# Router in two parts in a new order, the long convolution's first transform inside the combining stage, and an earlier second qkv product

### What is the reference?

```python
# level 0: linear attention, 16 heads of 8
q = softmax(heads(x @ Wq.T + bq)); k = softmax(heads(x @ Wk.T + bk)); v = heads(x @ Wv.T + bv)
# level 2: 16 heads of 64, no softmax
kv = einsum('bshd,bshe->bhde', k, v); out = (q @ kv * scale) @ W_o.T
# level 3: mixture of 8 experts, the best 2 of each token, 80 slots per expert and sequence
expert_weights = softmax(x @ gate_w.T); _, selected = top_k(expert_weights, 2)
count = cumsum(one_hot(selected), axis=1)          # position of a token in its expert's slots
dispatch = einsum('bsm,bsec->ebcm', x, dispatch_mask)
expert_out = (silu(dispatch @ w1) * (dispatch @ w3)) @ w2
final = einsum('ebcm,bsec->bsm', expert_out, combine_mask)
# level 4: long convolution by a Fourier transform
u = x @ Win.T + bin_;  y = irfft(rfft(u) * rfft(k)) + u * Dp;  out = y @ Wout.T + bout
```

### What does the change do?

Level 0: TensorE issues `qkv_product(1)` in front of `x_transpose(0, 1)`; the latter no longer waits for the projection's bias, which has a semaphore of its own; ScalarE's first exponential stands before its second `xT_out`.

Levels 2 and 3: `heads_out`, the layer norms, transposes and router products of chunks 0 and 1 move into the loop over sequences, VectorE's statistics between the kernel terms. The selection is done for tiles 0 to 7, and later for 8 to 15, behind six dispatch masks. ScalarE takes both halves of every gathered block, in one instruction each. Of the 14 products of `keep_clock` in this stretch three are left, at other places.

Levels 3 and 4: the transposes and projections of chunks 0 and 1 and the first transform stand between the combining products, in the two banks 0 and 1 for the first half; VectorE's spectral products stand between the layer norms of level 3.

Of the removed lines the diff shows the short pieces only; the rest stands in the kernel above. `router_exp(half)` and `top_two(half)` hold the instructions of the old selection for eight tiles.

```diff
+        def comb_bank(t):
+
+            return 0 if t <= HT // 2 else 2 * (t % 2)
+
+        def spectrum_bank(hb, k):
+            return 6 if k else 4 * hb
...
+            def spectra_sum(hb, k):
+                bs = slice(4 * hb, 4 * hb + 4)
+                pool.wait_ge(s_prod, 6 * hb + 2 * k + 2)
+                terms = prod_set(6 * hb + 2 * k)
+                g.tensor_tensor(yf[:, 2 * k:2 * k + 2, bs, :].rearrange("p s b c -> p s (b c)"),
+                                terms[:, :, 0, :], terms[:, :, 1, :], ALU.add).then_inc(s_yf, 1)
 
             pool.wait_ge(s_four, 48)
...
+            ln_rstd(3, 0)
+            ln_rstd(3, 1)
+            add_bias(4, 0, 2)
+            ln_rstd(3, 2)
+            add_bias(4, 1, 2)
+            ln_rstd(3, 3)
+            spectra_sum(0, 0)
+            spectra_sum(0, 1)
+            add_bias(4, 2, 2)
+            spectra_sum(0, 2)
+            add_bias(4, 3, 2)
+            for k in range(3):
+                spectra_sum(1, k)
...
             for s in range(BATCH + 5):
-                if s + 1 < NC:
-                    xT_out(0, s + 1)
                 if s < BATCH:
                     act.wait_ge(s_qsub, s + 1)
                     e = qkv[:, 2 * s:2 * s + 2, 0:256]
                     a.activation(e, e, ACT.Exp).then_inc(s_qexp, 1)
...
             for b in range(BATCH):
                 if b + 1 < BATCH:
                     gram_keys_out(b + 1)
+                if b == 5:
+                    xT_out(3, 0)
+                if b == 7:
+                    xT_out(3, 1)
                 head_products_out(b)
                 if 1 <= b + 1 < NC:
                     kernel_exp(b + 1)
+                if b == 4:
+                    ln_apply(2, 0)
+                if b == 6:
+                    ln_apply(2, 1)
                 if b >= 2 and b % 2 == 0:
                     l1M_out(b // 2 - 1)
+            router_exp(0)
             l1M_out(NC - 1)
...
+            ln_apply(2, 2)
+            ln_apply(2, 3)
+            xT_out(3, 2)
+            xT_out(3, 3)
...
+            def tokens_out(b):
+                act.wait_ge(s_xdp, 2 * b + 2)
+                bank = 4 + 2 * (b % 2)
+                a.activation(xd[:, :, b, :].rearrange("p (k e) s -> p k e s", k=2),
+                             ps[:, bank:bank + 2, 0:HALF_SLOTS].rearrange("p k (e s) -> p k e s", s=CAP),
                              ACT.Copy).then_inc(s_xda, 1)
...
+
+            tokens_out(0)
+            act.wait_ge(s_kfp, 1)
+            a.activation(kf, ps[:, 6:8, :].rearrange("p k (m c) -> p (k m) c", c=P), ACT.Copy).then_inc(s_kf, 1)
+            combT_out(0)
+            combT_out(1)
+            router_exp(1)
+            tokens_out(1)
+            combT_out(2)
+            combT_out(3)
+            tokens_out(2)
+            for b in range(3, BATCH):
+                tokens_out(b)
+                combT_out(2 * b - 2)
+                combT_out(2 * b - 1)
...
+            def router_max(half):
+                dve.wait_ge(s_lg, half + 1)
+                mx, lgs = half_of(half, r_mx, r_lg)
+                lg = ps[:, logits_bank(half), 0:HT * EXPERTS].rearrange("p (t e) -> p t e", e=EXPERTS)
+                link(v.tensor_reduce(mx, lg, AX.X, ALU.max))
+                v.tensor_tensor(lgs, lg, wide(mx), ALU.subtract).then_inc(s_lsub, 1)
...
+            def positions(half):
+                mask, pos = half_of(half, r_mask, r_pos)
+                dve.wait_ge(s_mask, half + 1)
+                dve.wait_ge(s_cnt, half + 1)
+                counted = ps[:, counts_bank(half), 0:HT * EXPERTS].rearrange("p (two b e) -> p b two e", two=2, e=EXPERTS)
+                v.tensor_tensor(pair(pos), counted, pair(mask), ALU.mult).then_inc(s_pos, 1)
...
+            for q in range(28):
+                kernel_terms(q)
+            ln_stats(2, 0)
+            for q in range(28, 45):
+                kernel_terms(q)
+            ln_stats(2, 1)
+            for q in range(45, NSTATE):
+                kernel_terms(q)
+            dve.wait_ge(s_kacc, 2 * NSTATE)
+            v.tensor_scalar(kT[:, 0, 0:1], kT[:, 0, 0:1], cols[:, 18:19], None, ALU.add).then_inc(s_kacc, 1)
+            router_max(0)
+            top_two(0)
+            ln_stats(2, 2)
             dve.wait_ge(s_kps, 1)
             v.tensor_copy(ktok, ps[:, 7, 0:2 * P].rearrange("p (i c) -> p i c", c=P)).then_inc(s_kt, 1)
...
+            ln_stats(2, 3)
+            positions(0)
+            dispatch(0)
+            dispatch(1)
+            dve.wait_ge(s_rstd, rstd_at(2, NC - 1) + 1)
+            normalise(x_tok, mv, rstd, (NT - 2, NT - 1)).then_inc(s_xtok, 1)
+            for t in range(2, HT - 2):
+                dispatch(t)
+            router_max(1)
+            top_two(1)
+            for t in (HT - 2, HT - 1):
+                dispatch(t)
+            positions(1)
+            for t in range(HT, NT):
...
+            def spectra_product(hb, k):
+                um, km = ((0, 0), (0, 2), (0, 4), (0, 6), (2, 0), (2, 2))[k]
+                dve.wait_ge(s_uf, 2 * hb + k // 4 + 1)
+                dve.wait_ge(s_kf, 1)
+                bank = spectrum_bank(hb, um // 2)
+                v.tensor_tensor(carve(A, 1024 * (6 * hb + k), 2, 4, P),
+                                ps[:, bank:bank + 2, :].rearrange("p m (b c) -> p m b c", c=P),
+                                kf[:, km:km + 2, :].unsqueeze(2).broadcast_to([P, 2, 4, P]),
+                                ALU.mult).then_inc(s_prod, 1)
+
+            dve.wait_ge(s_hd, 80)
+            ln_stats(3, 0)
+            ln_apply(3, 0)
+            ln_stats(3, 1)
             v.tensor_reduce(cols[:, 24:25], bw, AX.X, ALU.add, apply_absolute_value=True).then_inc(s_bsum, 1)
...
+            ln_apply(3, 1)
+            u_out(0)
+            ln_stats(3, 2)
+            u_out(1)
+            ln_apply(3, 2)
+            spectra_product(0, 0)
+            spectra_product(0, 1)
+            ln_stats(3, 3)
+            spectra_product(0, 2)
+            ln_apply(3, 3)
+            spectra_product(0, 3)
+            u_out(2)
+            spectra_product(0, 4)
+            u_out(3)
+            spectra_product(0, 5)
+            for k in range(6):
+                spectra_product(1, k)
...
-                    pe.wait_ge(s_x[c], 32 if c == 1 else 16)
+                    pe.wait_ge(s_x[c], 16)
...
+                if s == 0:
+                    qkv_product(1)
...
-                if s + 1 < BATCH:
+                if 0 < s < BATCH - 1:
...
+            gram_keys(0)
+            for b in range(BATCH):
+                if b + 1 < BATCH:
+                    gram_keys(b + 1)
+                if b == 3:
+                    heads_out(0)
+                if b == 5:
+                    x_transpose(3, 0)
+                    heads_out(1)
+                head_products(b)
+                if b == 5:
+                    router(0)
+                if b >= 2 and b % 2 == 0:
+                    sum_heads(b // 2 - 1)
+                if b == 6:
+                    x_transpose(3, 1)
             router(1)
-            router(2)
-            router(3)
+            sum_heads(BATCH // GB - 1)
+            heads_out(2)
+            heads_out(3)
...
+            keep_clock(1, 5)
+            counts(0)
+            ssm_spectrum()
+            keep_clock(1, 5)
...
+            x_transpose(3, 2)
+            gather(0)
+            x_transpose(3, 3)
+            router(2)
+            router(3)
+            comb_transpose(0)
+            pe.wait_ge(s_kf, 1)
+            gather(1)
+            pe.wait_ge(s_xda, 1)
+            keep_clock(1, 4)
+            comb_transpose(1)
+            gather(2)
+            counts(1)
+            for b in range(3, BATCH):
                 gather(b)
-                if b:
-                    comb_transpose(b - 1)
+                comb_transpose(b - 1)
...
+            def transform(hb, k):
                 pe.wait_ge(s_us, 2 * hb + 2)
...
+                if k:
+                    pe.wait_ge(s_prod, 6) if hb else pe.wait_ge(s_eo, BATCH)
+                for m, f in enumerate((0, 2)):
+                    mm = te.matmul(ps[:, spectrum_bank(hb, k) + m, :], four[:, 0, P * f:P * (f + 1)],
+                                   upair[:, 4 * hb:4 * hb + 4, k, :], start=True, stop=True)
+                mm.then_inc(s_uf, 1)
+
+            out_transpose(0)
+            for b in range(BATCH):
+                if b + 1 < BATCH:
+                    out_transpose(b + 1)
+                if b == 6:
+                    u_in(1)
+                pe.wait_ge(s_eo, b + 1)
+                for t in (2 * b, 2 * b + 1):
+                    for k in range(ST):
+                        mm = te.matmul(ps[:, t // CT, P * (t % CT):P * (t % CT + 1)], combT[:, t, P * k:P * (k + 1)],
+                                       eo[:, b, k, :], start=(k == 0), stop=(k == ST - 1))
+                    if t == 11:
+                        mm.then_inc(s_out, 1)
+                    if t == 10:
+                        x_transpose(4, 1)
```

(117 more changed lines are left out.)

104 lines of the change are left out of this document (10 added, 94 removed).

### What does the profiler show before the change?

One profiled execution on the slowest core, in us unless ns is written; L12 is line 12 of the kernel. 1 busy time (PEld: TensorE's weight loads), 2 busy tenths in 40 slices (PEclk: granted clock), 3 DMA queues, 4 the chain that ended last, 5 costly groups with the idle time before them and its releaser, 6 DMA issues.

```text
span 501.0 us, 7398 instructions
## 1 busy us (share of the span) xinstructions
PE 455.4 (91%) x2559; PEld 324.1 (65%) x2559; DVE 310.7 (62%) x834; ACT 214.1 (43%) x427; POOL 200.4 (40%) x236
## 2 busy tenths in 40 slices
PE   6788899899989799999999989989889989999893
PEld 4457578667766577666666659848556645667672
DVE  1597815289854785333333313579786989977785
ACT  1224642694434156333333332200574872463435
POOL 3497498100031589000000001277671325875523
PEclk9899999999999999999999999999999999999998
DMA  6930000400000000022222100000000000000002
GB/s 128 281 84 1 2 1 1 122 2 1 1 1 0 1 1 1 1 62 60 65 68 70 40 2 1 1 0 2 1 1 0 1 1 0 2 0 2 1 1 84
DMA packets 24813, 13.71 MB, mean 27 GB/s; under 512 B 7100, under 2 KB 24392, under 8 KB 24776
## 3 DMA queue, kind: packets, MB, share of 16 engines
q1 hardware_dynamic: 24776, 13.24, 9.9%
HBM read 12.18 MB, written 1.05 MB: 26 GB/s over the span
## 4 chain that ended last, share of the span: by engine, by line
PE 63%; DVE 16%; ACT 6%; POOL 6%; issue 5%; DMA 2%; SPq 1%; ACTq 0%; POOLq 0%; DVEq 0%
PE ps L1870 7%; PE ps L1840 5%; PE ps L1874 5%; PE ps L1899 4%; PE ps L1723 3%; DVE arena_b L1406 3%; PE ps L1684 3%; PE ps L1677 3%; PE ps L1741 3%; PE ps L1731 3%; PE ps L1817 2%; PE ps L1563 2%; DVE arena_a L1341 2%; PE ps L2064 2%; DMA bias_tok<-in_L_attn_bp 2%
## 5 line engine op out<-in xcount | busy, mean ns | idle before, releaser
L589 POOL TENSOR_SCALAR rstd<-mv 128x4 f32<-128x4 f32 x32 | 7.8, 242 | 196.7 <-DVE mv L1145 195.9
L1321 DVE TENSOR_TENSOR arena_a<-ps,arena_b 128x320 f32<-128x320 f32 (+1 forms) x64 | 31.4, 491 | 64.2 <-PE ps L1874 53.3
L917 ACT ACTIVATE arena_b<-ps 128x320 f32<-128x320 f32 (+1 forms) x64 | 27.9, 436 | 58.8 <-PE ps L1870 58.7
L1870 PE MATMUL ps<-arena_b,arena_a 128*128 128x320 f32 x128 | 46.2, 444 | 1.8 <-DVE arena_a L1321 1.0
L1140 DVE TENSOR_TENSOR x_tok<-ps,x_tok 128x512 f32<-128x512 f32 x20 | 13.6, 681 | 43.6 <-PE ps L1899 20.1
L592 POOL TENSOR_TENSOR rstd<-rstd,mhalf 128x4 f32<-128x4 f32 x32 | 34.5, 1080 | 2.7
L656 POOL TENSOR_TENSOR arena_a<-arena_a 128x640 f32<-128x640 f32 x16 | 27.4, 1747 | 17.3 <-DVE arena_a L1294 12.7
L1874 PE MATMUL ps<-arena_b,arena_a 128*128 128x320 f32 x96 | 33.7, 432 | 0.0
L1870 PEld LDWEIGHTS ps<-arena_b,arena_a 128*128 128x128 f32 x128 | 22.8, 189 | 16.5 <-issue 7.4
L1245 DVE SCALAR_TENSOR_TENSOR arena_a<-arena_a 128x128 f32<-128x128 f32 x126 | 33.2, 350 | 0.0
L1150 DVE TENSOR_SCALAR x_tok<-x_tok,mv,rstd 128x128 f32<-128x128 f32 x76 | 24.2, 381 | 10.2 <-POOL rstd L592 9.6
(11 more groups left out here) (290 smaller groups left out, 1073.5 us busy)
## 6 DMA issues: line engine op xcount, KB each, us to landing
arena_a<-in_L_ffn_w SPq DMA_DIRECT2D x16, 192.0 KB, 2.8
arena_a<-in_L_ffn_w SPq DMA_DIRECT2D x8, 224.0 KB, 2.4
x_tok<-in_L_attn_x SPq DMA_DIRECT2D x4, 256.0 KB, 6.8
arena_a<-in_L_ffn_w SPq DMA_DIRECT2D x32, 32.0 KB, 2.5
out<-x_tok SPq DMA_DIRECT2D x4, 256.0 KB, 2.3
arena_a<-in_L_ffn_w SPq DMA_DIRECT2D x2, 256.0 KB, 6.8
arena_a<-in_L_attn_W_q SPq DMA_DIRECT2D x1, 512.0 KB, 5.3
arena_a<-in_L_attn_W_k SPq DMA_DIRECT2D x1, 512.0 KB, 6.6
```

What stands on the lines that cost most here:

```text
L917: a.activation(esil[dst, n % 2, :], ps[src, 4 + n % 2, 0:HALF_SLOTS], ACT.Silu).then_inc(s_sil, 1)
L1321: v.tensor_tensor(eh[r, e % 2, j, HALF_SLOTS * hb:HALF_SLOTS * (hb + 1)], ps[r, (6 if full else 4) + m % 2, 0:HALF_SLOTS], esil[r, m % 2, ...
L1870: te.matmul(ps[:, 4 + n % 2, 0:HALF_SLOTS], ew13[e % 2][:, at:at + P], rhs, start=True, stop=True).then_inc(s_eh1, 1)
```

### How fast was the old version?

| | before |
|---|---|
| time, median of 3 runs | 501.95 us (501.55 to 502.79) |
| the profiled execution: its own time, its span | 502.75 us, 501.0 us |
| mean granted TensorE clock | 0.993 |
| busy: PE, DVE, ACT, POOL | 455.4, 310.7, 214.1, 200.4 us |
| share of the chain that ended last: PE, DVE, ACT, POOL | 63%, 16%, 6%, 6% |
| the chain reaches the experts' first Silu (L917) at | 199.70 us |
| the first combining product (L1899), the end of the last | 299.31 us, 320.71 us |

### Faster or slower?

Faster: a run takes 2.3% less time than it did.

| | before | after |
|---|---|---|
| time, median | 502.10 us (501.55 to 502.79) | 490.49 us (488.12 to 492.10) |
| ratio, 95% interval | 1 | 0.9772 (0.9747 to 0.9797) |
| the profiled execution: its own time, its span | 502.75, 501.0 us | 491.02, 489.3 us |
| mean granted TensorE clock | 0.993 | 0.986 |

The kernel is 11.6 us faster; 486 us had been forecast. The two spans are cut at six moments that both traces have, and the lengths are differences of those moments.

The account below looks back on a forecast made before the run. The prediction took the chain of waits as the bound, with three stretches of it changed and the expert products left as they are. Terms of 3.5 + 8 + 4.3 = 15.8 us gave 486 us, range 480.5 to 492.5 us.

Parts of the forecast that it names:

- the largest term: Router: selecting half of the tokens beside the last head products was forecast to gain 8 us.
- The first layer: Second qkv product directly behind the first, evacuated at about 12.1 us, 4.3 us earlier; 3.5 us of it survive.
- The router: Half the tokens selected beside the last head products; GpSimd starts at 156 us, 9.5 us earlier; 8 us are left.
- ScalarE's extra work: Router: extra layer norms on ScalarE delay some head products, part of the reduction from 9.5 to 8 us.
- the gap of the second selection: Router: 5 us of VectorE open a gap that four masks hide only in part; with head-product delays, 8 us left.
- The long convolution: Two spectral products and half of the projections done inside the combining; last spectral product at about 340.4 us: 4.3 us gained.
- The first half: Long convolution: with the work put inside the combining, TensorE finishes the combining about 3.6 us later.
- The second half: Long convolution: VectorE nevertheless reaches the last spectral product at about 340.4 us, a gain of 4.3 us.
- the forecast's end mark: Long convolution: VectorE's last product, forecast at about 340.4 us, where the 4.3 us gain was counted.
- its strongest way to the other side: Router: clock falls to 1.2 GHz, 33 us of TensorE work doubles for half the stretch, 504 us; slower had chance 0.04.

Follow-up runs that it names:

- the clock kept up: The changed kernel with three more clock-keeping products ahead of the last transpose of level 4: 489.14 us, ratio 0.9758.

### Why the prediction came out as it did

The main cause of the measured 11.6 us is the router's selection in two parts together with the order that makes it possible. The router part alone, on the kernel before, took 490.2 us against 501.3 us. With the selection in one piece again (behind the last norm, with the router products of the last two chunks ahead of it and eight more keep-clock products) and all else as changed, the kernel took 498.9 us against 490.5 us, so 8.4 us hang on the halving, of 10.7 us in all on that chip; in the traces, from the first product of level 2 to the experts' first Silu, it is 8.7 of 11.5 us, and the move of two chunks' norms and router products into the loop gives the other 2.8 us. The forecast of 486 us had the direction and the largest term, and its range (480.5 to 492.5 us) held the time; of its three terms one was too small, one too large and one had the wrong sign.

**The first layer, 3.5 us forecast, 2.0 us in the trace of the changed kernel.** The mechanism was right: the second qkv product no longer waits behind a transpose that waited for a bias. The size was not: the forecast took 4.3 us off the 16.45 us at which VectorE evacuated that product in one profile of the kernel before, and these 16.45 us held a fall of the clock. The granted clock was 0.50 from 13 to 16 us there, the transpose took 1.12 us and the product 2.65 us; in the kernel with the old first layer and the new router the same two took 0.66 and 1.46 us, and the evacuation was at 14.38 us. From the timeline of the kernel before:

```profile
12.86 1.12 PE L1563 MATMUL ps<-ident,x_tok 128*128 128x128 f32 x4 [2.34 <-DMA bias_tok<-in_L_attn_bp]
13.77 2.65 PE L1598 MATMUL ps<-wT,xT 128*128 128x384 f32 x4
```

In the new order the evacuation was at 11.69 us in a second profile of the changed kernel and at 12.29 us in that of the kernel without the convolution's part, about as forecast (12.1 us). So the order is worth 2.1 to 2.7 us there, and 1.5 to 2.0 us of it are left at the first product of level 2 (92.31 and 91.88 us against 93.84 us). In the profile of the changed kernel the evacuation was at 13.96 us, because the first product took 2.90 us (not 1.53) and the two keep-clock products behind it 2.38 us (not 1.88); the granted clock is 1.00 there, and why they took longer is open. The part is worth 2.4 us by the medians on one chip (490.2 us without it and without the convolution's part, 487.8 us with it).

**The router, 8 us forecast, 11.2 to 11.5 us measured.** Two numbers were off. GpSimd's first product was forecast 9.5 us earlier and came 11.5 us earlier, counted from the first `gram_keys` product: 58.07 us behind it, against 69.58 us. ScalarE's extra work was expected to hold up the head products; the loop's last `sum_heads` ended 50.0 us behind its first product against 46.3 us before, 3.7 us more for 4.6 us of TensorE work put in (outputs, transposes and router products of two chunks), so part of that work went into waits that were there. And 1.5 us were taken off for the gap of the second selection. The gap is there, 3.99 us, but the kernel before had one of 4.65 us in the same chain, where TensorE did the convolution's spectrum between the first two gathers; the change puts the spectrum ahead of them. From GpSimd's first product to the first Silu are 34.2 us in both. GpSimd's old gap, in its timeline of the kernel before:

```profile
177.30 20.28 POOL L656 TENSOR_TENSOR arena_a<-arena_a 128x640 f32<-128x640 f32 x12 [4.65 <-PE ps L1827]
```

Lesson of this step: a new gap was priced without looking for the old one that it replaces.

**The long convolution, 4.3 us forecast, 1.0 us lost in the trace and some 2 us of the time.** This is the step that failed: "with two products and half of the projections done inside the combining, TensorE finishes that about 3.6 us later, yet VectorE reaches the last product at about 340.4 us". (The kernel with this part undone took 0.9733 of the time of the kernel before, the changed kernel 0.9772 and, in a second run, 0.9765; the intervals overlap.) The first half missed by 1.1 us: from the start of the combining products to the last norm's first instruction were 26.1 us, not 21.4, 4.7 us more in place of 3.6. Put in were two transposes (0.4 and 0.5 us), two projections (0.9 us each) and the first transform (1.7 us). The second half missed by 4.2 us: from there to the end of the last spectral product 16.1 us were forecast and 20.3 us were needed (23.9 before). The largest piece is 2.0 us of VectorE: the four instructions that normalise the last chunk take 3.13 us in place of 1.11 us, because GpSimd's sum of 2.34 us began 0.07 us ahead of them. Before, all norms were done before GpSimd's first sum; the interleaving is what lets the two meet. TensorE then waits 3.02 us, and its granted clock falls to 0.50, which is 1.2 GHz, from about 318.5 to 322 us: the transpose takes 1.12 us for 0.66, the keep-clock product 1.91 us for 1.02. The rest are VectorE's waits of 1.11 and 0.95 us for the projections and transforms. With GpSimd's sum held back by one wait, the stretch from the first combining product to the end of the last spectral product took 43.2 us against 46.4 us; with only the clock kept up, 45.2 us. So up to there the meeting cost 2.0 us and the clock 1.2 us, and without both the rearrangement gains 2.2 us over the kernel before (45.4 us), half of what was forecast.

Half of these 2.2 us are lost again one step further, since the forecast's end mark, VectorE's last spectral product, is not what the next step waits for. Behind the spectral products VectorE runs two instructions of 128x128 that, in every kernel here, end only when GpSimd's sums have ended, and only then it adds the level's output to x: 48.4 us behind the first combining product before the change, 49.6 us in the changed kernel, 48.5 us with the clock kept up, and 47.3 us with the sum held back. With the sum held back GpSimd is behind: its last sums end at 333.26 us, and the two VectorE instructions beside them take 1.38 and 2.33 us, where they took 2.28 and 0.35 us before the change. So at this point the meeting and the clock cost some 1.1 us each, and without them the rearrangement gains 1.1 us. Timeline of the kernel with the sum held back:

```profile
326.29 6.97 POOL L689 TENSOR_TENSOR arena_b<-arena_a 128x1024 f32<-128x1024 f32 x3
331.08 2.33 DVE L1449 SCALAR_TENSOR_TENSOR arena_b<-arena_b,cols 128x128 f32<-128x128 f32 x1
333.33 0.68 DVE L1186 TENSOR_TENSOR x_tok<-ps,x_tok 128x512 f32<-128x512 f32 x1
```

The sum-held-back kernel is no faster than the one without the convolution's part (488.1 and 487.8 us on one chip). In their profiles the 1.1 us gained here are lost in the first layer, whose code the two share: the first product of level 2 is at 93.95 us in the one and at 92.31 us in the other, where the very first qkv product took 2.90 and 1.53 us. How much the convolution's part would give at the same start was not tried.

**Clock-keeping products.** The forecast named as its strongest way to the other side a fall of the clock around the router that doubles half of its 33 us, and a kernel at 504 us (486 plus half of 33 is 502.5). It happened in small: the granted clock is 0.80 and 0.86 from 155 to 165 us, and one gather takes 4.01 us in place of 2.32 us. It cost nothing: with the router part alone the clock was full in this place, and the way from the first product of level 2 to the first Silu was 92.6 us, against 92.3 us with the dip. GpSimd's weights for the second half start at 165.80 us with it and at 165.71 us without. The rows of the two kernels for 155 to 165 us (busy time of PE, PEld, DVE, ACT, POOL, then the clock), the changed one and the router part alone:

```profile
155.00:160.00 5.00, 4.12 (x23) 3.12 (x24) 4.84 (x6) 2.87 (x5) 4.77 (x3) 0.80 0.01 2
160.00:165.00 5.00, 4.11 (x18) 2.78 (x17) 4.32 (x16) 1.58 (x3) 1.81 (x2) 0.86 0.01 3
```

```profile
155.00:160.00 5.00, 4.12 (x26) 3.30 (x26) 4.76 (x6) 2.88 (x5) 4.84 (x3) 1.00 0.02 5
160.00:165.00 5.00, 4.12 (x21) 2.79 (x20) 4.40 (x16) 2.20 (x4) 1.73 (x2) 1.00 0.00 0
```

**The sum.** The forecast time missed the median by 4.5 us, and by the trace its gain of 15.8 us missed the measured 11.7 us by 4.1: 1.5 too much in the first layer, 3.5 too little in the router, 5.3 too much in the convolution, and 0.8 lost in the experts and behind the convolution, where nothing was forecast. (Behind it the granted clock was 0.89 from 345 to 360 us, and 1.00 in the same work before; that this is the cause was not tested.) An underrated router hid a convolution's part that was forecast with the wrong sign, so it is luck in part that the forecast came this close.

### What carries over to other kernels?

A serial selection on VectorE that the whole chip waits for is worth cutting in halves when the first half's inputs can be made early: here 8.4 us, for some 18 more instructions of 0.2 us. When work is interleaved to fill an idle engine, look at which instructions now run beside each other, not only at the sum of their durations: here a single-source VectorE instruction from SBUF to SBUF, beside a two-source GpSimd instruction, stood still until that ended. A wait added on the engine that is not urgent gave back about 2 us here; but follow it to the next place where the two meet: of 3.2 us won at the last spectral product 2.3 us were left one step further.

### What did the runs show of the hardware?

GpSimd held VectorE up for some kinds of instruction and not for others. The four SBUF to SBUF normalising instructions took 1.11 us alone and 3.13 us when GpSimd's 2.34 us sum began first. One of the four took 2.36 us and the others 0.33 us each, overlapping a little: GpSimd's sum ends at 315.57 plus 2.34, 317.91 us, and the first of the four at about 318.0 us. The blocked time is shown as busy time of the instruction, not as idle time before it. The spectral products, which read one operand from PSUM and one from SBUF, ran beside GpSimd's sums at 1.14 us each (ten in 11.39 us) and were not slowed. The Trainium skill, "SBUF — State Buffer", section "SBUF: two separate sides", says that GpSimd shares one port pair with VectorE's instructions that are in a two-port mode or have two inputs from SBUF, that the pair is an exclusive lock, and that whichever starts first keeps it for its whole instruction. The trace agrees for the normalising instructions, by the arithmetic above, if they are in such a mode, which no run here shows.

The granted clock differs between executions of one program, at the same instructions. Ahead of the convolution's last transpose, TensorE waited 3.0 us in both profiles of the changed kernel; the mean granted clock from 320 to 330 us was 0.91 in one and 0.69 in the other, and the stretch took 46.4 and 48.9 us. The kernel with the convolution's part undone, which has no such wait, spread over 0.4 us in four runs (487.6 to 488.0), the one with GpSimd's sum held back over 1.8 us, and the changed kernel over 4.0 and 5.2 us (488.1 to 492.1 and 487.9 to 493.1). But the kernel with the router part alone, which has no such wait either, spread over 2.6 us (489.25 to 491.82). The two profiles show one source of that spread, and not the only one.
